# A vision block on eight cores: another order of TensorE around the last attention sums, a bias row inside the embedding product, and two banks cleared by ScalarE

## What was changed

A bias row joins the product of each own tile: one matmul with a contraction of 1, whose left operand is 1 on the rows that get the bias. GpSimd's two operations for the own pattern, with one of three slots of `posb`, fall away. In `PE_ORDER` the fill W2, the bank clears C2 and C3 and both fills D2 fall away, E3 goes ahead of T1, M8 goes ahead of U0 and U1, and U2 moves behind the spread product. ScalarE clears the two banks with copies of zeros, behind its step Q4; the V products wait for that. `SPLIT` goes from 8 to 6 of 16 units on GpSimd, the rest on VectorE.

```diff
-SPLIT = BATCH_UNITS[LAST] // 2
+SPLIT = BATCH_UNITS[LAST] * 3 // 8
...
-        brow = sb("brow", [1, D + 128], embedding)
+        brow = sb("brow", [1, D + 128 + OR], embedding)
...
-        PE_ORDER = ("E0 E1 E2 T0 W2 T1 E3 T2 Q0 E4 T3 S0 Q1 T4 E5 S1 E6 T5 S2 Q2 T6 M0 M1 E7 S3 E8 T7 S4 "
-                    "Q3 T8 M2 E9 S5 A0 S6 T9 M3 M4 Q4 A1 M5 G0 S7 S8 M6 C2 G1 V0 C3 V1 M7 G2 D2 G3 U0 D2 M8 U1 U2").split()
+        PE_ORDER = ("E0 E1 E2 T0 E3 T1 T2 Q0 E4 T3 S0 Q1 T4 E5 S1 E6 T5 S2 Q2 T6 M0 M1 E7 S3 E8 T7 S4 "
+                    "Q3 T8 M2 E9 S5 A0 S6 T9 M3 M4 Q4 A1 M5 G0 S7 S8 M6 G1 V0 V1 M7 G2 G3 M8 U0 U1").split()
...
-        ACT_ORDER = ("T0 T1 T2 Q0 T3 X0 Q1 T4 X1 T5 X2 Q2 T6 X3 T7 X4 Q3 T8 X5 A0 T9 X6 Q4 A1 G0 X7 X8 G1 V0 V1 G2 G3 "
+        ACT_ORDER = ("T0 T1 T2 Q0 T3 X0 Q1 T4 X1 T5 X2 Q2 T6 X3 T7 X4 Q3 T8 X5 A0 T9 X6 Q4 C2 C3 A1 G0 X7 X8 G1 V0 V1 G2 G3 "
                      "U0 U1").split()
...
-                    last = mm(emb_bank[i % 2][0:m, 0:D], src, wtok[:, k, :], start=(k == 0), stop=(k == PC - 1))
+                    last = mm(emb_bank[i % 2][0:m, 0:D], src, wtok[:, k, :], start=(k == 0), stop=(i >= OT and k == PC - 1))
+                if i < OT:
+                    last = mm(emb_bank[i][0:m, 0:D], brow[:, D + 128:D + 128 + OR], brow[:, 0:D], start=False, stop=True)
                 last.then_inc(emb_ps, 1)
...
             def own_v(t):
                 if t == 0:
                     pe.wait_ge(attn1_in, ATTN1_IN)
+                pe.wait_ge(cleared, t + 1)
...
                 .then_inc(spread_ps, 1)
 
+            own_u(2)
             own_u(3)
...
+            def clear_inverse(s):
+
+                act.wait_ge(q_sb, QUERY_COPIES * len(CHUNKS))
+                act.wait_ge(k_sb, KEY_COPIES * len(CHUNKS))
+                copy(inv_bank[s][:, 0:NP * S], idle[:, 0:NP * S]).then_inc(cleared, 1)
...
-                if i in (0, OT, OT + 1):
-                    dve.wait_ge(pos_ready[pattern], 1)
+                if i == 0:
+                    dve.wait_ge(pos_in[0], 16)
+                if i in (OT, OT + 1):
+                    dve.wait_ge(pos_ready[i % 2], 1)
...
-            pool.wait_ge(pos_in[0], 16)
             pool.wait_ge(btok_sb, 1)
-            G.tensor_scalar(posb[0:OR, 0, :], btok[0:OR, :], own_pos[:, D:D + 1], None, ALU.mult).then_inc(bias_masked, 1)
-            pool.wait_ge(bias_masked, 1)
-            G.tensor_tensor(posb[0:OR, 0, :], posb[0:OR, 0, :], own_pos[:, 0:D], ALU.add).then_inc(pos_ready[0], 1)
```

More of the change, by code:

```diff
@@ L198, in build @@
         pt_oth = sb("pt_oth", [128, XT, PC, XR], embedding)
-        posb = sb("posb", [128, 3, D], embedding)
-        own_pos = sb("own_pos", [OR, D + 1], embedding)
+        posb = sb("posb", [128, 2, D], embedding)
+        own_pos = sb("own_pos", [OR, D], embedding)
         btok = sb("btok", [128, D], embedding)
-        brow = sb("brow", [1, D + 128], embedding)
+        brow = sb("brow", [1, D + 128 + OR], embedding)
         embedding_end = nc.sbuf_base
@@ L335, in build @@
         idle_ready = sem("idle_ready")
-        pos_ready, zeroed, zeroed2, cls_done = sems("pos_ready", 3), sem("zeroed"), sem("zeroed2"), sem("cls_done")
+        pos_ready, zeroed, zeroed2, cls_done = sems("pos_ready", 2), sem("zeroed"), sem("zeroed2"), sem("cls_done")
         dve_step = sem("dve_step")
@@ L368, in build @@
         an_zero, an_weighted = sem("an_zero"), sem("an_weighted")
-        rowmax_done = sem("rowmax_done")
-        bias_masked = sem("bias_masked")
+        rowmax_done, cleared = sem("rowmax_done"), sem("cleared")
         euler_set = sem("euler_set")
@@ L508, in _ @@
                     sp.dma_start(cst[:, 0:EARLY_COLS], consts_early).then_inc(consts_in, 16)
-                    sp.dma_start(posb[:, 1, :], pos_oth[0]).then_inc(pos_in[1], 16)
+                    sp.dma_start(posb[:, 0, :], pos_oth[0]).then_inc(pos_in[1], 16)
                 if t == 1:
-                    sp.dma_start(posb[:, 2, :], pos_oth[1]).then_inc(pos_in[2], 16)
+                    sp.dma_start(posb[:, 1, :], pos_oth[1]).then_inc(pos_in[2], 16)
                 if t == 2:
@@ L668, in sums @@
                 last.then_inc(cs_ps, 1)
[L670 to L681, removed]
             def turn_pair(dst, t, m):
@@ L727, in _ @@
             run(PE_ORDER, {"W": lambda n: keep_busy(cs_bank, n), "E": embed, "T": turn, "Q": qk, "S": scores, "M": sums, "A": own_at, "G": own_gram, "V": own_v,
-                           "C": clear_inverse, "U": own_u, "D": fill})
+                           "U": own_u})
             pe.wait_ge(fixed_set, 3)
@@ L1001, in _ @@
             copy(btok[:, :], bank[2][:, 0:D]).then_inc(btok_sb, 1)
-            run(ACT_ORDER, {"T": turned, "Q": queries, "X": exp, "A": own_at, "V": own_v, "U": own_u, "G": own_g})
+            run(ACT_ORDER, {"T": turned, "Q": queries, "X": exp, "A": own_at, "V": own_v, "U": own_u, "G": own_g, "C": clear_inverse})
             def inverse(t, k):
@@ L1094, in front @@
                 m = TILE_ROWS[i]
-                pattern = 0 if i < OT else 1 + (i - OT) % 2
+                pos = own_pos if i < OT else posb[0:m, i % 2, :]
                 h = hown[:, i, :] if i < OT else hx[:, i % 2, :]
                 dve.wait_ge(emb_ps, i + 1)
-                if i in (0, OT, OT + 1):
-                    dve.wait_ge(pos_ready[pattern], 1)
+                if i == 0:
+                    dve.wait_ge(pos_in[0], 16)
+                if i in (OT, OT + 1):
+                    dve.wait_ge(pos_ready[i % 2], 1)
                 if i >= OT + 2:
                     dve.wait_ge(xn_done, i - 1)
-                VE.tensor_tensor(h, emb_bank[i % 2][0:m, 0:D], posb[0:m, pattern, :], ALU.add).then_inc(h_done, 1)
+                VE.tensor_tensor(h, emb_bank[i % 2][0:m, 0:D], pos[0:m, :], ALU.add).then_inc(h_done, 1)
                 dve.wait_ge(h_done, i + 1)
@@ L1427, in _ @@
             pool.wait_ge(pos_in[1], 16)
-            G.tensor_tensor(posb[:, 1, :], posb[:, 1, :], btok[:, :], ALU.add).then_inc(pos_ready[1], 1)
+            G.tensor_tensor(posb[:, 0, :], posb[:, 0, :], btok[:, :], ALU.add).then_inc(pos_ready[0], 1)
             tile(1)
             pool.wait_ge(pos_in[2], 16)
-            G.tensor_tensor(posb[:, 2, :], posb[:, 2, :], btok[:, :], ALU.add).then_inc(pos_ready[2], 1)
+            G.tensor_tensor(posb[:, 1, :], posb[:, 1, :], btok[:, :], ALU.add).then_inc(pos_ready[1], 1)
             run(POOL_ORDER, {"R": tile, "C": class_token, "N": softmax, "A": own_a, "H": own_bias})
@@ L1492 @@
     emb = a["L0_tok_emb_table"]
-    pos_own, pos_oth, b_row = np.zeros((OR, D + 1), f), np.zeros((2, 128, D), f), np.ones((1, D + 128), f)
+    pos_own, pos_oth, b_row = np.zeros((OR, D), f), np.zeros((2, 128, D), f), np.ones((1, D + 128 + OR), f)
     b_row[0, 0:D] = a["L0_tok_b"]
     for b in range(PER):
-        pos_own[b * S:b * S + TOK, 0:D] = emb[0:TOK]
-        pos_own[b * S + 1:b * S + TOK, D] = 1
+        pos_own[b * S:b * S + TOK] = emb[0:TOK]
+        b_row[0, D + 128 + b * S] = b_row[0, D + 128 + b * S + S - 1] = 0
     for p in range(2):
```

## The computation

```python
h = patches @ W + b                      # class row: 0 instead
h = concat([cls, h], 1) + emb_table[:37]
h = h + nystrom(layernorm(h))            # attention 1, 12 heads
h = h + block(layernorm(h))              # attention 2 and 8 experts, top 2
# in attention 1, the pseudo-inverse of attn2 (softmax of q k^T):
col, row = abs(x).sum(-1), abs(x).sum(-2)
z = x.T / (max(col) * max(row))          # the maxima go over ALL 32 images
for _ in range(6):
    xz = x @ z
    z = 0.25 * z @ (13 * I - xz @ (15 * I - xz @ (7 * I - xz)))
```

## Baseline

| | us |
|---|---|
| time, median of 3 runs (range) | 171.03 (170.90 to 171.19) |
| the profiled execution's own time | 171.15 |
| its span on the slowest core (core 1) | 169.3 |
| spans of the eight cores | 167.7 to 169.3 |
| TensorE busy | 160.5 (95%) |
| VectorE busy | 94.7 (56%) |
| ScalarE busy | 64.7 (38%) |
| GpSimd busy | 51.8 (31%) |
| granted TensorE clock, mean | 1.000 |

### Its profile

One profiled execution on the slowest core, in us unless ns is written; L12 is line 12 of the kernel. 1 busy time (PEld: TensorE's weight loads), 2 busy tenths in 40 slices (PEclk: granted clock), 3 DMA queues, 4 the chain that ended last, 5 costly groups with the idle time before them and its releaser, 6 DMA issues. The chain is left out here.

```text
span 169.3 us, 6346 instructions; the slowest of 8 cores (167.7 to 169.3 us)
## 1 busy us (share of the span) xinstructions
PE 160.5 (95%) x2750; PEld 140.9 (83%) x2750; DVE 94.7 (56%) x284; ACT 64.7 (38%) x173; POOL 51.8 (31%) x101
## 2 busy tenths in 40 slices
PE   7899999999999989998999998999989999999982
PEld 5679898879969675887999987978879999999982
DVE  1026467878878788475666636874577244433311
ACT  3001357336264564323333343045446144443320
POOL 8044330475414422333665617301510000000000
PEclk9999999999999999999999999999999999999999
DMA  6799873899920000000000009994000000000000
GB/s 111 211 280 317 294 179 83 255 295 326 322 81 4 2 0 4 4 4 0 0 0 6 0 16 365 267 306 168 0 4 0 4 0 4 2 6 0 4 0 27
DMA packets 7232, 16.72 MB, mean 99 GB/s; under 512 B 1362, under 2 KB 3435, under 8 KB 7212
## 3 DMA queue, kind: packets, MB, share of 16 engines
q1 hardware_dynamic: 7094, 16.38, 32.3%
q10 hardware_dynamic: 118, 0.06, 0.1%
HBM read 16.32 MB, written 0.11 MB: 97 GB/s over the span
## 5 line engine op out<-in xcount | busy, mean ns | idle before, releaser
L1066 ACT ACTIVATE ht_sb<-ps,b1t_sb 128x148 f32<-128x148 f32 x48 | 15.9, 380 | 22.7 <-PE ps L901 19.8
L1345 DVE TENSOR_TENSOR ht_sb<-ht_sb,cb_sb 128x148 f32<-128x148 f32 x48 | 13.4, 312 | 19.7 <-ACT ht_sb L1066 19.3
L901 PE MATMUL ps<-xm_sb,w1t_sb 64*128 64x148 f32 x288 | 21.1, 293 | 0.1
L901 PEld LDWEIGHTS ps<-xm_sb,w1t_sb 64*128 64x128 f32 x288 | 18.9, 187 | 1.6 <-issue 1.2
L917 PE MATMUL ps<-ht_sb,w2t_sb 128*64 128x148 f32 x288 | 19.9, 291 | 0.0
L917 PEld LDWEIGHTS ps<-ht_sb,w2t_sb 128*64 128x64 f32 x288 | 17.9, 137 | 0.9 <-issue 0.9
L1441 POOL TENSOR_TENSOR v_sb<-x_sb,cst_sb 128x228 f32<-128x228 f32 x24 | 14.3, 624 | 13.6 <-PE ps L750 13.6
L1376 POOL TENSOR_TENSOR ex_sb<-ex_sb,rz_sb 114x608 f32<-114x608 f32 (+2 forms) x9 | 9.6, 1068 | 26.2 <-DVE rz_sb L1160 26.2
L592 PE MATMUL ps<-first_in_sb,pt_oth_sb 128*126 128x192 f32 x96 | 17.2, 329 | 0.0
L592 PEld LDWEIGHTS ps<-first_in_sb,pt_oth_sb 128*126 128x126 f32 x96 | 15.5, 188 | 0.4 <-issue 0.4
L945 ACT ACTIVATE qm_sb<-ps,cst_sb 64x252 f32<-64x252 f32 (+3 forms) x40 | 15.3, 448 | 1.1 <-PE ps L629 0.9
(11 more groups left out here) (178 smaller groups left out, 239.1 us busy)
## 6 DMA issues: line engine op xcount, KB each, us to landing
w1t_sb<-w SPq DMA_DIRECT2D x8, 576.0 KB, 10.9
w2t_sb<-w SPq DMA_DIRECT2D x8, 576.0 KB, 6.5
pt_oth_sb<-pat_oth SPq DMA_DIRECT2D x8, 378.0 KB, 9.6
pickt_sb<-pick SPq DMA_DIRECT2D x1, 512.0 KB
first_in_sb<-first SPq DMA_DIRECT2D x1, 402.0 KB, 6.9
wqk_sb<-wqk SPq DMA_DIRECT2D x2, 144.0 KB, 7.9
wv_sb<-wv SPq DMA_DIRECT2D x4, 72.0 KB
wproj_sb<-wproj SPq DMA_DIRECT2D x1, 288.0 KB
```

Source lines behind the costliest of these rows:

```text
L901: last = mm(h_bank[hidden_bank(j + i)][:, 0:MC], w1t[rows, e, f // 2, c, :], xm[rows, c, :], start=(c == 0), stop=(c == KC - 1))
L1066: nc.scalar.activation(ht[:, j % RING, :], h_bank[hidden_bank(j)][:, 0:MC], ACT.Gelu, bias=b1t[:, e, f:f + 1])\
L1345: VE.tensor_tensor(ht[:, j % RING, :], ht[:, j % RING, :], cb[:, j // FC, :], ALU.mult).then_inc(hc_done, 1)
```

## Measured

The edit cost 0.87% of the run time.

The changed kernel takes 172.53 us (median of 6 runs) against 171.06 us (6 runs of the kernel before beside them): ratio 1.0087, 95% interval 1.0062 to 1.0112. It is slower by about 1.5 us. The ratios here and further on leave out executions that were clearly slower than the rest of the same kernel (here two of 175.5 us, one of them the profiled one; the other four took 172.31 to 172.72 us), and the medians are over all.

What follows compares the result with a forecast made beforehand. It took TensorE's order to set the time in both places that matter: 171.03 - 1.3 + 0.65 = 170.4 us, with 170.3 us likeliest because a slowest core may absorb part of the charge; range 169.5 to 171.1 us.

Steps and rivals of the forecast that it cites:

- The two bank clears: Moved off TensorE, where it then waits for batch 7's input, to ScalarE, which has room: alone they bring nothing.
- strongest way to the other side: Without clears and fills TensorE idles before batch 7's sums, its clock drops, ending at about 172.5 us; slower had 0.16.
- The order around the last sums: After the attention sums: batch 8's sums 1.5 us earlier, 0.2 us charged for one more U product; gain about 1.3 us.
- The beginning: At the start: a bias row per own tile, 0.7 us before the second tile's normalization; 0.65 us charged on the slowest core.
- GpSimd's bias work: At the start: this work, which leaves, was ready before the matmuls or about level with them.
- tile 2's turn: At the start: it already waited for VectorE's normalized rows at 18.66 us, so the leaving fill doesn't give the 0.7 us back.

## Looking back

### Why the prediction was wrong

It forecast 170.3 us, a gain; the kernel takes 172.53 us against 171.06 us, a loss of about 1.5 us. **The main cause is TensorE's clock: with the two bank clears gone from its list, TensorE waits 1.72 us instead of 0.43 us for the last softmax weights but one, and about the end of that wait its granted clock falls to 0.50 (1.2 GHz) for ten to fourteen microseconds, on all eight cores.** With that wait filled by four dummy matmuls and nothing else changed, the distance from the first query product to the inverse's last product is 78.0 to 78.5 us instead of 81.3 to 82.5 us, on average over the cores 78.3 instead of 81.8 us: the low clock costs some 3.5 us. With the clears alone moved to ScalarE in the kernel before, the clock falls on all eight cores likewise and the time rises to 175.21 us. The times of the kernel with the dummy matmuls (169.30 to 172.47 us in four executions) scatter too much to show the gain; with the clears put back on TensorE the changed kernel took 170.70 us, less than before (ratio 0.9945, 0.9903 to 0.9986).

Point by point:

- **"The two bank clears leave TensorE where it then waits anyway for batch 7's input, and ScalarE has room for them, so they alone bring nothing." This is the step that failed.** It is true that TensorE waited there: batch 7's sums start 48.8 us behind the first query product on core 1 of before, of the changed kernel and of the one with dummy matmuls alike. It is false that work in a wait is worth nothing: it was this work that held the clock. Moving it away, with nothing else changed, cost 1.8% (0.8 to 2.8%). The prediction had this mechanism as its strongest way to the other side, at 172.5 us, but gave all slower outcomes together only 0.16. That 172.5 us is also what was measured is in part luck, since it was not worked out from any row. It also blamed the fills that leave; with the fills kept and only the clears moved the clock fell on all eight cores, and with the clears kept and the fills gone it fell for 4 to 7 us on four of 24 cores. The profile before showed what was at stake: by its PE rows TensorE was busy for 3.40 of the 3.40 us up to 67.6 us, and without the clears that became 2.05 us. The Trainium skill, page "TensorE: Matmul & The Clock Gate", Part 1 on the HAM clock gate, says that the throttled state is the default and that activity releases it, with 1.2 and 2.4 GHz as its two speeds; the trace agrees on the two speeds: 0.50 recorded behind the wait, and 96 matmuls of the inverse in 3.36 us instead of 1.95 us.
- The order around the last sums, a gain of 1.3 us: right in mechanism, too small. Cores whose clock stays up gain 1.6 to 1.7 us (53.7 or 53.8 instead of 55.4 us from the first query product to the inverse's first). On core 1 of the kernel with dummy matmuls 1.72 us come from batch 8's sums (1.34 us behind batch 7's instead of 3.06), where 1.5 us were forecast, and 0.05 us are given back behind them (3.64 instead of 3.59 us), where 0.2 us were charged. GpSimd, with its smaller share of the last weights, is all but in time: those sums wait 0.15 us for it there. With the new order alone the kernel took 170.24 us, 0.75% (0.34 to 1.17%) less than before.
- The beginning, a charge of 0.65 us: not found, because a second step failed. The bias row is no cheaper than thought: it holds TensorE for 0.47 us per own tile (12.46 to 12.93 us on core 1), where 0.36 us were reckoned. But GpSimd's bias work, which leaves, was said to be ready before the matmuls or about level with them, and on core 1, whose rows it read, that was so. On six of before's eight cores VectorE's first addition waited for GpSimd's pattern (on core 7 it ran at 10.56 us, with TensorE's product done at 8.74 us), and on 15 of the 16 cores of the two other traced kernels with the old beginning. So what the row costs, the pattern gives back: the addition came at 10.3 us on average with the new beginning alone, at 10.5 us before. The second tile's row hardly shows: its addition follows the first tile's by 2.63 us with the rows and by 2.59 us without on nearly all cores. That tile 2's turn hangs on the second tile's chain in VectorE is confirmed, as that chain from its first addition to the turn took 4.89 us (13.09 to 17.98) against 4.90 us (13.76 to 18.66) before. But where it begins differs between executions by as much as the charge: on the core read for the prediction the last piece of the first tile's data had come late (8.64 us; 7.67 us after) and the second tile's weight loads ran slowly. With the new beginning alone the ratio is 1.0021 (0.9979 to 1.0062); with the new order and the new beginning together and the clears on TensorE it is 0.9915, with the new order alone 0.9925. That the bias row costs exactly nothing isn't shown.
- The balance, by the distance from the first query product to the inverse's last, averaged over the eight cores: 79.9 us before, 78.3 us with the new order and the dummy matmuls, 81.8 us with the change. So 1.6 us are gained by the order and 3.5 us lost to the clock, 1.9 us net. The first query products of the profiled executions came at 17.8 us on average instead of 18.3 us, which leaves 1.4 us, beside 1.5 us in the measured time of the slowest core.

### What to carry to other kernels

Before moving work off TensorE out of a wait, count what is left in that stretch: if the engine would stand idle, put fills there, or leave the "useless" instructions where they are. A gain from the order and a loss from the clock can sit in one change; look at the granted clock by stretch and core before judging the order. Read start-up costs over all cores, since the front of one core in one execution differs by more than a microsecond from the next.

### What the runs showed of the hardware that was not expected

- The low clock outlasts its occasion. On core 1 of after it stayed down from about 67.7 to 78.0 us, although TensorE was busy for 6.70 of 6.70 us from 67.6 to 74.3 us. Two of its cores, and five of the kernel with the clears alone moved, stayed down for 14 us.
- A full list doesn't guard wholly. With the new order and either the clears on TensorE or dummy matmuls in the wait, one or two cores of eight still had a dip of 4 to 7 us (with the order alone, clock 0.66 on core 3 from 67.6 to 74.3 us, 1.00 on core 0), with a wait of only 0.43 to 0.46 us ahead. The 16 traced cores that have the old order and its fills as well as the clears had none there, but order and fills were not tried apart. Nor is the kernel before free of slower cores: in 14 of its 42 executions beside the experiments one or two cores list a mean clock of 0.988 to 0.990 and a span of 170.0 to 171.2 us; those have no trace. Why those cores isn't settled.
- At the start some cores' TensorE is slower for longer than others', and the granted clock doesn't tell it: from 5 to 19 us it reads 1.00 on each of the three cores below. The weight loads of the second tile do. The first row below is core 1 of before, the second core 1 of after, the third core 6 of the kernel with dummy matmuls in the wait, whose first query product came at 20.3 us:

```profile
L592 PEld LDWEIGHTS ps<-first_in_sb,pt_own_sb x7: 250/250/250, 10.3 to 12.2; 128*76 128x76 f32 x7
```

```profile
L591 PEld LDWEIGHTS ps<-first_in_sb,pt_own_sb x12: 143/147/147, 10.4 to 12.0; 128*76 128x76 f32 x12
```

```profile
L591 PEld LDWEIGHTS ps<-first_in_sb,pt_own_sb x12: 202/250/250, 10.7 to 14.0; 128*76 128x76 f32 x12
```

A load takes 147 ns on one core and 250 ns on another at the same point of the program. The Trainium skill, same page and part, says that the number of slow matmuls at the start varies from run to run; these rows agree in that the slow stretch has another length on each core, but with the granted clock at 1.00 they don't show that it is the same thing. In three profiled executions (before, with the dummy matmuls, and with the clears back on TensorE) the core with the slowest of these loads had the longest span of the eight: 169.3, 169.0 and 168.9 us.
